# Second attention of a two-layer block: sums from the product with the values, and a new order of the two memory steps

**Profiler page.** How to read it: one execution, slowest core, us unless ns; L and a number is a source line. 1 busy time by engine, 2 the same in 40 slices (tenths; PEclk the granted TensorE clock), 3 DMA queues, 4 the chain that set the end, 5 groups by cost and what they waited for, 6 DMA issues and landing times. The chain is left out here.

```text
span 1130.2 us, 25053 instructions; the slowest of 8 cores (1121.1 to 1130.2 us)
## 1 busy us (share of the span) xinstructions
PE 995.0 (88%) x9722; PEld 664.0 (59%) x9722; DVE 779.5 (69%) x1569; ACT 648.3 (57%) x1422; POOL 364.3 (32%) x635
## 2 busy tenths in 40 slices
PE   3999976899989858988869999999998688799997
PEld 1454435576656524444457878777876465467885
DVE  4435425589999646799838989999988645466653
ACT  3234227777666638898946666666554144227763
POOL 2433422123334116788721031312122245332000
PEclk9999997899999969999989999999999869989999
DMA  8501700000000050000020000100000151003551
GB/s 263 153 2 35 263 0 2 1 2 1 1 2 2 2 196 1 1 1 1 1 81 2 2 2 3 39 2 2 3 2 2 18 195 38 1 2 130 188 167 39
DMA packets 13454, 52.24 MB, mean 46 GB/s; under 512 B 2635, under 2 KB 2891, under 8 KB 10008
## 3 DMA queue, kind: packets, MB, share of 16 engines
q1 hardware_dynamic: 12904, 47.49, 12.8%
q10 hardware_dynamic: 432, 3.15, 0.9%
HBM read 49.58 MB, written 1.05 MB: 45 GB/s over the span
## 5 line engine op out<-in xcount | busy, mean ns | idle before, releaser
L643 ACT ACTIVATE x_probs<-x_banks,x_ntop 128x77 f32<-128x77 f32 x256 | 79.2, 335 | 22.4 <-DVE x_ntop L525 22.4
L1297 POOL TENSOR_TENSOR a_rs<-a_mv,all_eps 128x1 f32<-128x1 f32 x16 | 3.0, 189 | 197.1 <-DVE a_mv L1346 197.1
L1102 PE MATMUL f_banks<-store_first,f_qxT 128*128 128x512 bf16 x128 | 42.1, 413 | 22.3 <-ACT f_qxT L1038 22.3
L1112 PE MATMUL f_banks<-store_store,f_qhT 128*128 128x512 bf16 x256 | 57.9, 379 | 2.3 <-DVE all_x L1023 1.5
L2089 DVE TENSOR_TENSOR store_store<-store_store 128x1024 bf16<-128x1024 f32 x30 | 37.2, 1241 | 28.1 <-ACT store_store L2139 28.0
L987 DVE SCALAR_TENSOR_TENSOR f_hid<-f_banks,store_scale,f_b 128x512 f32<-128x512 f32 x64 | 45.4, 745 | 15.0 <-DMA f_b<-in_b_f 9.0
L643 ACT ACTIVATION_READ_ACCUMULATOR x_probs<-x_banks,x_ntop 128x1 f32 x256 | 55.1, 215 | 0.0
L1641 PE MATMUL a_banks<-a_xh,store_wh 128*128 128x128 bf16 x512 | 50.4, 222 | 3.2 <-ACT a_v L1534 1.8
L2394 PE MATMUL l_banks<-all_x,store_store 128*128 128x256 bf16 x384 | 48.4, 277 | 4.2 <-DVE all_x L2117 3.2
L1641 PE MATMUL a_banks<-a_xl,store_wh 128*128 128x128 bf16 x512 | 50.5, 222 | 0.0
L1641 PE MATMUL a_banks<-a_xh,store_wl 128*128 128x128 bf16 x512 | 50.4, 222 | 0.0
(11 more groups left out here) (380 smaller groups left out, 3010.6 us busy)
## 6 DMA issues: line engine op xcount, KB each, us to landing
store_store<-in_w_f SPq DMA_DIRECT2D x32, 512.0 KB, 4.3
store_store<-in_w_f SPq DMA_DIRECT2D x8, 1024.0 KB, 16.8
all_x<-in_x SPq DMA_DIRECT2D x16, 256.0 KB, 3.6
store_store<-in_w_x SPq DMA_DIRECT2D x4, 1024.0 KB, 8.4
store_store<-in_w_a ACTq DMA_DIRECT2D x3, 1024.0 KB, 12.2
store_store<-in_w_x0q SPq DMA_DIRECT2D x1, 1024.0 KB, 9.0
store_store<-in_w_x0k SPq DMA_DIRECT2D x1, 1024.0 KB, 10.9
store_store<-in_w_x0v SPq DMA_DIRECT2D x1, 1024.0 KB, 13.7
```

The costliest lines, as they stand in the source:

```text
L643: e = nc.scalar.activation(probs[:, p, h], psS(j)[:, n], ACT.Exp, bias=ntop[:, p, h:h + 1], accum_out=total[:, p, h:h + 1])
L1102: mm = nc.tensor.matmul(psH(n), qxT[:, p, c, :], ffn.up(c)[:, n * D:(n + 1) * D], start=c == 0, stop=c == DC - 1)
L1112: mm = nc.tensor.matmul(psY, qhT[:, p, c, :], ffn.down(c), start=c == 0, stop=c == FC - 1)
```

**Timings so far.**

| what | us |
| --- | --- |
| time, median of 3 runs | 1129.07 |
| profiled execution, its own time | 1132.04 |
| profiled execution, span of the slowest core (core 1) | 1130.2 |
| TensorE matmul busy over the span | 995.0 (88%) |
| VectorE busy over the span | 779.5 (69%) |
| ScalarE busy over the span | 648.3 (57%) |
| step of the second attention, from one `attend` to the next (707.34 to 725.83) | 18.49 |
| first projection of the second attention, last `attend` | 581.3, 890.4 |
| row sum on VectorE, mean of one | 1.202 |

**Computes.**

```python
sq = _sigma(q)                                   # elu + 1
denom_q = jnp.sum(sq * z[:, :, None, :], axis=-1, keepdims=True) + EPS
A_mem = jnp.matmul(sq, M) / denom_q
scores = jnp.where(causal, -jnp.inf, jnp.matmul(q, jnp.swapaxes(k, -2, -1)) * inv_sqrt_dk)
A_dot = jnp.matmul(jax.nn.softmax(scores, axis=-1), v)
A_s = beta * A_mem + (1.0 - beta) * A_dot
sk = _sigma(k)
denom_k = jnp.sum(sk * z[:, :, None, :], axis=-1, keepdims=True) + EPS
V_prev = jnp.matmul(sk, M) / denom_k
M_new = M + jnp.einsum('bhtk,bhtv->bhkv', sk, v - V_prev)
z_new = z + jnp.sum(sk, axis=-2)
```

**Patch.**

- The value tiles `vpair` get a 33rd column per head, set to 1 once, so that `attend` puts the row sum of each head beside its 32 attended values (66 columns per matmul instead of 64). The reduction `sums` on VectorE goes; reciprocal and factor move to the head of `combine`.
- The attended values are written into the two banks that hold the scores and the transposed probabilities, instead of a bank of their own; `local_scores` now waits for `combine` of the tile before.
- TensorE: the first `sum_update` moves from ahead of `turn_xn` to behind `keys`; the second `read_memory` moves from ahead of `values` to behind them.
- VectorE: `low_a` comes ahead of the first `read_memory`, the first `remember` right ahead of `combine`, `sigma_k` ahead of the second `read_memory`.
- The clearing of `vpair` (now twice 1056 columns, and the ones) moves from the second to the ninth step on GpSimd in the feed-forward stage before.

```diff
@@ -920,11 +920,14 @@
                         nc.gpsimd.affine_select(out=half, in_=half, compare_op=ALU.is_ge, fill=NEG, base=0,
                                                 pattern=[[-1, SEG]], channel_multiplier=1).then_inc(causal_made, 1)
                     pool.wait_ge(causal_made, 3)
-                if t == 1:
-                    nc.gpsimd.memset(inf.vpair_flat, 0.0)
                 if t == 2 * DC:
                     pool.wait_ge(wl_made, 2 * DC)
                     nc.gpsimd.memset(inf.kdiag_flat, 0.0)
+                    nc.gpsimd.memset(inf.vpair_flat, 0.0).then_inc(causal_made, 1)
+                    for n in range(2):
+                        pool.wait_ge(causal_made, 4 + n)
+                        nc.gpsimd.memset(inf.vpair[n * SEG:(n + 1) * SEG, :, :, :, n, DK], 1.0).then_inc(causal_made, 1)
+                    pool.wait_ge(causal_made, 6)
 
             run_stages(pool, [(3, round_h), (0, late(x_roots)), (2, h_root), (2, add_b2), (2, split_weights), (2, clear)])
 
@@ -1136,8 +1139,8 @@
 
         self.kdiag_flat = store[:, 4 * F:5 * F]
         self.kdiag = self.kdiag_flat.rearrange("p (b c s g t) -> p b c s g t", b=2, c=DC, s=2, g=2)
-        self.vpair_flat = store[:, 3 * F:4 * F]
-        self.vpair = self.vpair_flat.rearrange("p (b s j n) -> p b s j n", b=2, s=2, j=H // 2)
+        self.vpair_flat = store[:, 3 * F:7 * F].rearrange("p (b n) -> p b n", b=2)[:, :, 0:2 * H * (DK + 1)]
+        self.vpair = self.vpair_flat.rearrange("p b (s j n k) -> p b s j n k", s=2, j=H // 2, n=2)
         self.loaded = ph.sem("loaded")
         self.store = store
 
...
-        total = ph.sb("total", [P, 2, H])
-        psT, psA, psB, psP = ps[:, 0], ps[:, 1], ps[:, 2], ps[:, 5]
+        psT, psA, psB = ps[:, 0], ps[:, 1], ps[:, 2]
+        psP = ps[:, 3:5, 0:H * (DK + 1) // 2].rearrange("p r (c n k) -> p r c n k", c=DC, n=2)
...
@@ -1418,30 +1421,22 @@
                 masked = psS.rearrange("t (n k) -> t n k", n=H)
                 nc.vector.tensor_reduce(top[:, p], masked, AX_X, ALU.max).then_inc(top_ready, 1)
                 reached(dve, top_ready, t)
-                freed(dve, total_ready, t)
                 freed(dve, pT_psum, t, 2, 2)
                 nc.vector.tensor_tensor(score[:, p], masked, top[:, p].unsqueeze(2).to_broadcast([P, H, SEG]),
                                         ALU.subtract).then_inc(shifted, 1)
 
-            def sums(t, p):
-
-                reached(dve, e_ready, t)
-                nc.vector.tensor_reduce(total[:, p], score[:, p], AX_X, ALU.add).then_inc(total_ready, 1)
-                reached(dve, total_ready, t)
-                nc.vector.reciprocal(inv[:, p], total[:, p]).then_inc(inv_ready, 1)
+            def combine(t, p):
+
+                reached(dve, pv, t)
+                nc.vector.reciprocal(inv[:, p].rearrange("p (r c n) -> p r c n", r=2, c=DC),
+                                     psP[:, :, :, :, DK]).then_inc(inv_ready, 1)
                 reached(dve, inv_ready, t)
-                by_chunk = "p (c r n) -> p c r n"
-                nc.vector.tensor_tensor(inv_r[:, p].rearrange(by_chunk, c=DC, n=2),
-                                        inv[:, p].rearrange("p (r c n) -> p c r n", c=DC, n=2),
-                                        rest[:].rearrange(by_chunk, c=DC, n=2), ALU.mult).then_inc(invr_ready, 1)
-
-            def combine(t, p):
-
+                nc.vector.tensor_tensor(inv_r[:, p], inv[:, p], rest[:], ALU.mult).then_inc(invr_ready, 1)
                 reached(dve, invr_ready, t)
-                reached(dve, pv, t)
                 freed(dve, aT_psum, t)
-                nc.vector.tensor_tensor(heads(a[:, p]), heads(psP), inv_r[:, p].unsqueeze(2).to_broadcast([P, H, DK]),
-                                        ALU.mult).then_inc(mixed_ready, 1)
+                nc.vector.tensor_tensor(a[:, p].rearrange("t (c r n k) -> t r c n k", c=DC, r=2, n=2), psP[:, :, :, :, 0:DK],
+                                        inv_r[:, p].rearrange("t (r c n) -> t r c n", r=2, c=DC).unsqueeze(4)
+                                        .to_broadcast([P, 2, DC, 2, DK]), ALU.mult).then_inc(mixed_ready, 1)
                 reached(dve, mixed_ready, t)
                 reached(dve, fm_ready, t, 2, 2)
                 nc.vector.tensor_tensor(a[:, p], a[:, p], from_memory[:, p], ALU.add).then_inc(a_ready, 1)
@@ -1459,8 +1454,8 @@
                 reached(dve, y_psum, t)
                 nc.vector.tensor_tensor(x[:, t], psB, x[:, t], ALU.add).then_inc(x_added, 1)
 
-            run_stages(dve, [(4, shift), (3, read_memory(0)), (5, low_a), (4, sums), (3, remember(0)), (2, sigma_q),
-                             (1, low_xn), (0, statistics), (4, combine), (3, read_memory(1)), (2, sigma_k),
+            run_stages(dve, [(4, shift), (5, low_a), (3, read_memory(0)), (2, sigma_q), (1, low_xn), (0, statistics),
+                             (3, remember(0)), (4, combine), (2, sigma_k), (3, read_memory(1)),
                              (5, residual), (3, remember(1)), (1, once(context_weights)),
                              (10, each(low_inner)), (6, finish(choose_last))])
 
@@ -1529,7 +1524,7 @@
                 freed(act, vd_ready, t, 2, 2)
                 for s in range(2):
                     for n in range(2):
-                        nc.scalar.copy(vpair[n * SEG:(n + 1) * SEG, p, s, :, n * DK:(n + 1) * DK],
+                        nc.scalar.copy(vpair[n * SEG:(n + 1) * SEG, p, s, :, n, 0:DK],
                                        psA[rows[s]].rearrange("t (j n k) -> t n j k", n=2, k=DK)[:, n]).then_inc(pair_ready, 1)
                 nc.scalar.copy(v[:, p], psA).then_inc(v_ready, 1)
 
@@ -1558,7 +1553,8 @@
             act.wait_ge(inf.loaded, 32)
             nc.scalar.activation(beta[:], beta[:], ACT.Sigmoid).then_inc(beta_made, 1)
             act.wait_ge(beta_made, 1)
-            nc.scalar.activation(rest[:], beta[:], ACT.Copy, scale=-1.0, bias=1.0).then_inc(beta_made, 1)
+            nc.scalar.activation(rest[:].rearrange("p (r c n) -> p r c n", r=2, c=DC),
+                                 beta[:].rearrange("p (c r n) -> p r c n", r=2, c=DC), ACT.Copy, scale=-1.0, bias=1.0).then_inc(beta_made, 1)
             run_stages(act, [(3, keep_sk), (5, high_a), (4, exponentials), (2, keep_q), (4, keep_pT), (1, high_xn),
                              (2, keep_k), (2, keep_v), (0, normalise), (3, once(high_context)), (5, each(high_w2)),
                              (9, each(high_inner))])
@@ -1666,7 +1662,7 @@
             def local_scores(t, p):
 
                 reached(pe, k_read, t, 4, 4)
-                freed(pe, pT_ready, t, 2, 2, back=1)
+                freed(pe, mixed_ready, t, back=1)
                 if t == 0:
                     pe.wait_ge(mask_made, 1)
                 for b in range(2):
@@ -1691,19 +1687,18 @@
             def attend(t, p):
 
                 reached(pe, pair_ready, t, 4, 4)
-                freed(pe, mixed_ready, t, back=1)
                 for g in range(2):
                     reached(pe, pT_ready, t, g + 1, 2)
                     for c in range(DC):
                         j = 2 * c + g
                         for s in range(2):
-                            mm = nc.tensor.matmul(psP[rows[s], j * 2 * DK:(j + 1) * 2 * DK], pT[:, g, c, rows[s]],
-                                                  vpair[:, p, s, j], start=True, stop=True)
+                            mm = nc.tensor.matmul(psP[rows[s], g, c].rearrange("t n k -> t (n k)"), pT[:, g, c, rows[s]],
+                                                  vpair[:, p, s, j].rearrange("t n k -> t (n k)"), start=True, stop=True)
                 mm.then_inc(pv, 1)
 
 
-            run_stages(pe, [(3, turn_sk), (3, read_memory(0)), (5, turn_a), (2, queries), (4, turn_probs), (3, sum_update(0)),
-                            (1, turn_xn), (2, keys), (4, attend), (3, read_memory(1)), (2, values),
+            run_stages(pe, [(3, turn_sk), (3, read_memory(0)), (5, turn_a), (2, queries), (4, turn_probs), (1, turn_xn),
+                            (2, keys), (3, sum_update(0)), (4, attend), (2, values), (3, read_memory(1)),
                             (5, out_projection), (3, sum_update(1)), (3, local_scores)])
 
 
```

More of the change, by code:

```diff
@@ L1226, in l1_attention @@
                  "den_ready rden_ready beta_ready vprev_ready vd_ready fm_ready u_psum m_ready scores "
-                 "top_ready shifted e_ready pair_ready total_ready inv_ready invr_ready pT_psum pT_ready pv mixed_ready "
+                 "top_ready shifted e_ready pair_ready inv_ready invr_ready pT_psum pT_ready pv mixed_ready "
                  "a_ready aT_psum ah_ready al_ready y_psum x_added beta_made picked_ready chosen").split()
@@ L1231, in l1_attention @@
          den_ready, rden_ready, beta_ready, vprev_ready, vd_ready, fm_ready, u_psum, m_ready, scores,
-         top_ready, shifted, e_ready, pair_ready, total_ready, inv_ready, invr_ready, pT_psum, pT_ready, pv, mixed_ready,
```

(1 more changed line is left out.)

**After the run.** Change in run time: +0.48%.

The kernel after takes 1136.21 us (median of 6 runs, 1134.47 to 1137.04), the kernel before 1130.05 us in the six runs beside it (1129.07 us without one of 1208.14 us); the ratio is 1.0048 with a 95% interval of 1.0034 to 1.0061. It is slower by 0.34 to 0.61%, some 5.4 us by the ratio; the medians lie 6 to 7 us apart.

What follows compares the result with a forecast made beforehand. TensorE was taken to set the pace in the second attention, VectorE loaded to nine tenths. From 1129.1 us, less 4 for removed VectorE work, plus 5.5 for late updates and 0.5 for wider attended values: about 1131 us, range 1125 to 1137 us.

Steps and rivals of the forecast that it cites:

- the wider attended values: Attended values on TensorE in the second attention: 66 columns instead of 64 were to add about 0.5 us.
- The removed work: VectorE's 1.20 us row sum in 16 tiles: worth only TensorE's idle time, 3 to 4 us with fill and drain.
- The step that failed: Second memory update: output projection alone covers VectorE's 2.72 us chain, so 0.4 us late in 14 tiles, about 5.5 us.
- The rival named for slower: VectorE isn't free when second read-out ends: update 0.9 us late in 14 tiles, 1138 us; slower by over 0.3% had 0.35.

**Why the time fell inside the range, and where the account was wrong.**

The forecast was 1131 us, no change that counts, with a range of 1125 to 1137 us. Measured were 1136.21 us and a ratio of 1.0048, just inside the range and clear of "no change"; slower by over 0.3% had a chance of 0.35. That the range held is in part luck: the two terms left out, 5.7 us in the first two steps and 1.4 us ahead of the second attention, were met by 3.7 us too much for the later steps and 0.5 us too much for the wider attended values.

**The main cause of the slowdown** is the filling of the pipeline of the second attention. Behind the moved second read-out only the output projection (2.6 us) covers VectorE's chain of 2.72 us, and in the first two steps with a memory there is no output projection yet: TensorE waits 2.96 and 2.90 us where it waited 0.37 and 0.62 us, and right behind the first of these waits its granted clock is 0.66 over 5 us instead of 1.00, part of that stretch at the lower of its two levels (1.2 instead of 2.4 GHz), so that the next read-out takes 1.97 us instead of 1.07. The two steps take 37.8 us instead of 32.1: on the core that was read the waits account for 4.9 us, the lower clock for 1.6 us, and some 0.6 us are won elsewhere. With nothing but the second read-out moved behind the values in the kernel before, the same two waits appear and the two steps take 38.2 us. With nothing but the order of before put back in these two steps, on TensorE and VectorE, they take 32.7 us, the granted clock stays at 1.00, the later ones are unchanged, and the second attention is 5.1 us shorter than in the kernel after. Why the clock falls behind the wait of 2.96 us and not behind that of 2.90 us no run shows.

**The removed work came out at about the size given, but not from the source given.** The forecast gave the lighter VectorE 3 to 4 us, from the idle time of TensorE in two stretches of 40 us; it found 2.9 us there, but between 600 and 880 us there was 7.2 us of it, so the two stretches were no bound. Four steps in which VectorE also splits weights fell from 19.18 to 18.61 us (2.3 us), the drain from 31.9 to 30.4 us: 3.8 us. How much of this is the row sum isn't isolated, as no kernel removed it alone. In the same four steps VectorE's sigma of the keys also fell, from 1.10 us beside a product on GpSimd to 0.69 us, and with the second read-out or the first update moved alone, row sum kept, the drain was 0.8 and 0.5 us shorter too.

**The step that failed: "the second update should come about 0.4 us late in each tile that has all stages, some 14 of them: about 5.5 us".** The mechanism is right: waits of 0.45 and 0.31 us are in the trace, and with VectorE's last product cut to a quarter they vanish and the steps fall from 18.74 and 18.61 to 18.34 and 18.23 us. The update comes 0.38 to 0.52 us later behind the output projection, as forecast. Two sizes are wrong. The tiles that don't have all stages were left out, and they pay 5.7 us, the whole chain instead of its uncovered end. And where all stages run, the new order gives back 0.28 us a step at the hand-overs, so that the nine ordinary steps grew by only 0.12 to 0.26 us each, 1.8 us in all (242.2 - 242.7 + 2.3).

**The wider attended values were a term of 0.5 us and cost nothing:** the stage takes 1.08 us from its start to the next, with 64 columns as with 66.

**A term was missing: GpSimd in the feed-forward stage before.** The forecast's sum has no term for the moved clearing, and GpSimd is busy only 32% of the span. But the clearing moved into a step that already had one, and the rounding that the next matmuls need stands behind it in the same queue. GpSimd before and after (core 0), from one clearing to the rounding:
```profile
492.69 1.81 POOL L927 MEMSET store_store<- 128x2048 f32 x1
494.46 0.20 POOL L60 TENSOR_TENSOR all_carried<-all_minus_half 128x1 f32<-128x1 f32 x1
494.62 2.08 POOL L901 TENSOR_SCALAR f_qh<-f_hid 128x2048 bf16<-128x2048 f32 x1
```
```profile
497.63 1.80 POOL L925 MEMSET store_store<- 128x2048 f32 x1
499.37 1.86 POOL L926 MEMSET store_store<- 128x2112 f32 x1
501.29 0.53 POOL L929 MEMSET store_store<- 64x32 f32 x2
501.90 0.19 POOL L60 TENSOR_TENSOR all_carried<-all_minus_half 128x1 f32<-128x1 f32 x1
502.05 1.90 POOL L901 TENSOR_SCALAR f_qh<-f_hid 128x2048 bf16<-128x2048 f32 x1
```
1.93 us pass before, 4.42 after. Two steps of the feed-forward stage, from one row maximum to the next, grew from 9.30 to 10.59 and from 10.2 to 11.5 us (means of the eight cores), 2.6 us together, of which the next step gave back 0.5 us. From the first row maximum to the last the stage takes 144.8 to 145.1 us in the five kernels that have the moved clearing and 142.8 to 143.1 us in the three that haven't. The second attention starts 572.5 to 573.1 us into the span in the five kernels that have the moved clearing and 570.3 to 571.2 us in the three that haven't, the kernel before among them. No kernel moved the clearing alone, so this rests on comparing traces.

**The rival named for slower** (VectorE not free when the read-out ends, 0.9 us in 14 tiles) is seen only in part: in four steps of 18.75 us VectorE comes some 0.1 us late (it starts on the read-out 1.25 us behind the read-out's start instead of 1.10 us), since one small product of it took 1.12 instead of 0.17 us beside GpSimd.

Two things came out that the forecast didn't need but that explain the change. The two moves on TensorE are one: with the read-out put back alone the kernel took 1138.66 us (ratio 1.0068), now waiting for the addition to the memory instead (0.5 us in each of 11 steps). And the moved update goes with the new order on VectorE: moved alone in the kernel before it cost 24 us (ratio 1.0214), as VectorE stood 2.25 us in each step in front of an addition whose input came later, with other work ready behind it. The Trainium skill, "PSUM — Partial Sum Buffer", section "Engine vs sequencer instructions", says that the queues of ScalarE, VectorE and GpSimd are strictly first in, first out; this trace agrees, on VectorE with its 2.25 us and on GpSimd with the rounding behind the clearing.

The sum by rows of the two traces: +1.4 us until the second attention starts, +0.2 until its first step with a memory, +5.7 in two steps, -0.5 in thirteen, -1.5 in the drain, 0.0 in the rest: +5.3 us, against about 5.4 us by the ratio.

**What to carry to other kernels.**

In a loop that runs over two engines and back (read-out, chain on VectorE, update, addition, next read-out), write down for each of the gaps which independent work of the other engine covers it, and do it for the first and the last steps too, where some of that work doesn't exist: a stage moved behind another takes its cover out of one gap and puts it into the next. An order that is best in the full pipeline can lose more in two filling steps (5.7 us here) than it gains in thirteen full ones (0.5 us), and the filling steps can keep their own order. And an engine that is idle for two thirds of the time still delays what stands behind a one-time task in its queue; put such a task into the step that has none, not beside another.

**What the runs showed that was not expected.**

- **Small matmuls next to each other are cheaper than apart.** In the order before, the 64x32 update stood between transposes on the full 128x128 array; after, it stands beside `attend` (128x64). From start to next start, the transposes of the probabilities went from 0.98 to 0.88 us, the update from 0.43 to 0.38, the next transposes from 0.47 to 0.44 and the second read-out, which no longer follows `attend`, from 1.01 to 0.90: 0.28 us of 18.5 for the same work. The Trainium skill, "TensorEngine Tiling (Array Packing)", section "Key Properties", says that a change of tiling mode drains TensorE; there is one such change fewer, and the trace agrees in kind, though no run here isolates it.
- **A product of 16 columns took 1.12 us instead of 0.17 us** in each of the four steps of 18.75 us. VectorE and GpSimd of the kernel after, in the same microseconds:
```profile
715.11 1.12 DVE L1434 TENSOR_TENSOR a_inv_r<-a_inv,store_rest 128x16 f32<-128x16 f32 x1
```
```profile
715.05 1.15 POOL L1286 TENSOR_TENSOR store_first<-store_store,store_first 128x512 bf16<-128x512 f32 x1
```
  VectorE's product ends with GpSimd's. The Trainium skill, "SBUF — State Buffer", section "Who interferes with whom", says that a VectorE instruction with two SBUF inputs contends with a GpSimd instruction that reads SBUF, and that the port pair they share is an exclusive lock. The 1.12 us agree. But in the next step the same product started at 733.86, beside a one-input GpSimd instruction that reads SBUF and runs from 733.82 to 735.40 us, and took 0.17 us. Here the measurement decides: of these two only the two-input instruction of GpSimd held it up.
